# Second expert layer routed through DRAM, gate statistics moved to GpSimd, and a four-deep batch pipeline in the last stage

### What is the reference?

```python
def _L1_attn_ref(x, Wq1, Wk1, Wq2, Wk2, Wv, Wo, gw1, gb1, gw2, gb2, gw3, gb3):
    ...
    attn1 = softmax(q1 @ k1.T * scale); attn2 = softmax(q2 @ k2.T * scale)   # 8 heads of 16, 746 x 746
    gate_in = concatenate([_window_stats(attn1, 2), _window_stats(attn2, 2)])  # mean, std, max, min of each row
    hid = relu(gate_in @ gw1 + gb1)
    hid = relu(hid @ gw2 + gb2)
    alpha = sigmoid(hid @ gw3 + gb3)
    fused = alpha_full * attn1 + (1.0 - alpha_full) * attn2
    ...
    return out @ Wo

def _L1_ffn_ref(x, switch_w, switch_b, expert_w, expert_b):      # E = 16 experts, 128 x 128 each
    ...
    probs = softmax(xf @ switch_w.T + switch_b)
    route_probs = max(probs); routes = argmax(probs)
    pos = (place of the token among all tokens of its expert)
    keep = pos < capacity                                        # capacity = int(1.2 * N / E)
    y = buf @ expert_w[e].T + expert_b[e]
    out = where(keep, y, xf) * route_probs
    return out
h = h + _L1_attn_ref(_layernorm(h), ...)
h = h + _L1_ffn_ref(_layernorm(h), ...)
```

### What was edited?

The dense 16-expert layer is replaced by one that writes the tokens of a batch, sorted by expert, into DRAM (an indirect DMA from GpSimd). Tile e holds the first 128 tokens of expert e; up to 5 further tiles hold what is over, and their expert weights are fetched by number. The 21 tiles are loaded, transposed, multiplied with one expert each (the bias as a second matmul), stored to DRAM, and gathered back into token order. The row statistics move from VectorE in the third stage to GpSimd in the second, four steps at a time, in four parts, one in each step. The gate network of batch 0 runs among the last attention steps. The third stage becomes 11 iterations without a loop; in iteration i the engines work on the gates of batch i+1, the fusion of batch i, the routing of batch i-1, the experts of batch i-2 and the output of batch i-3. Buffers for the second expert layer and an image of its weights are written to DRAM in the first stage.

```diff
+NV = L // P
+NJ1 = E1 + NV
+NG1 = -(-NJ1 // 4)
...
-def third_part(run, fori):
-    run(0, 0, True, False)
-    run(1, 1, True, True)
-    run(2, 0, True, True)
-    with fori(1, B // 2 - 1) as g:
-        run(2 * g + 1, 1, True, True)
-        run(2 * g + 2, 0, True, True)
-    run(B - 1, (B - 1) % 2, True, True)
-    run(B, B % 2, False, True)
...
+FUSE = {
+    "fuse": (5, 7, 0, 0, 0),
+    "wo": (8.6, 0, 11.5, 14.5, 0),
+    "x4n": (0, 0, 16.5, 0, 0),
+}
+ROUTE = {
+    "x4t": (0.5, 2, 0, 0, 0),
+    "route": (3, 5.5, 5, 0, 0),
+    "pick": (8, 0, 6.5, 0, 0),
+    "rank": (0, 0, 9, 10.8, 0),
+    "tiles": (0, 0, 10.5, 0, 0),
+    "rest": (0, 0, 0, 15.9, 0),
+    "keep": (0, 0, 13.9, 0, 0),
+    "y0": (0, 0, 18.5, 0, 0),
+    "rows": (0, 0, 0, 0, 26.5),
+    "weights": (0, 0, 0, 0, 30),
+}
+END = {
+    "gather": (0, 0, 0, 0.5, 0),
+    "mix": (0, 0, 20.5, 0, 24),
+}
+FFN1 = (6, 7, 0, 0, 8)
+FFN1_STEP = 1.9
+def third_plan(engine, i):
+    out = []
+    for kind, items, b in (("end", END, i - 3), ("route", ROUTE, i - 1), ("fuse", FUSE, i), ("gates", GATES, i + 1)):
+        out += [(at[engine], kind, x, b) for x, at in items.items()] * (0 <= b < B)
+    out += [(FFN1[engine] + FFN1_STEP * n, "ffn", x, i - 2) for n, x in enumerate(ffn1_pieces())] * (0 <= i - 2 < B)
+    return [(kind, x, b) for _, kind, x, b in sorted(out, key=lambda item: item[0])]
...
+def third_part(engine, run):
+    for i in range(B + 3):
+        run(third_plan(engine, i))
...
+            def prepare_experts():
+                sp.wait_ge(s["wb_stored"], 16)
+                sp.wait_ge(s["nat_sb"], N_NAT + 1)
+                sp.dma_start(wb_dram[:, :, 0:C].rearrange("e d f -> d e f"), w_nat[:, FRONT_NAT:, :]).then_inc(s["wb_stored"], 16)
+                sp.wait_ge(s["ex_split"], 1)
+                sp.dma_start(wb_dram[:, 0:PARTS, C:BW],
+                             ex_parts[:, :, :].rearrange("e a c -> e (a c)").bitcast(F32).rearrange("e (a c) -> e a c", a=PARTS)
+                             ).then_inc(s["wb_stored"], 16)
+                for dst in xs1_dram:
+                    sp.dma_start(dst.rearrange("(n p) c -> p n c", p=P),
+                                 hid2[:, 0:C].unsqueeze(1).to_broadcast((P, NJ1, C))).then_inc(s["xs1_zeroed"], 16)
...
+            def load_weights(b, j):
+                need(sp, s["up1_ps"], NJ1 * b)
+                settle(sp, s["sp_passed"])
+                e = sp.value_load(eid1[0:1, NV * b + j:NV * b + j + 1], min_val=0, max_val=E1 - 1)
+                sp.dma_start(wb[:, E1 + j, :], wb_dram[bass.ds(e, 1), :, :].rearrange("a d f -> d (a f)")).then_inc(s["wv_ready"], 16)
+            def third(kind, item, b):
+                if item == "weights":
+                    sp.wait_ge(s["eid1_sb"], b + 1)
+                    for j in range(NV):
+                        load_weights(b, j)
+                elif item == "rows":
+                    need(sp, s["turn1_ps"], NG1 * b)
+                    sp.wait_ge(s["scattered1"], 16 * NT * (b + 1))
+                    for i, (j, k) in enumerate(LOADS1):
+                        sp.dma_start(xs1[:, j:k, :], xs1_dram[b % 2][j * P:k * P, :].rearrange("(n p) c -> p n c", p=P)
+                                     ).then_inc(xs1_loaded[i], 16)
+                elif kind == "ffn" and item[0] == "up":
+                    g = item[1]
+                    n = len(group1(g))
+                    sp.wait_ge(s["out1_sb"], NG1 * b + g + 1)
+                    need(sp, s["gathered1"], 16 * NT * (b - 1))
+                    sp.dma_start(ys1_dram[b % 2][4 * g * P:(4 * g + n) * P, :].rearrange("(n p) c -> p n c", p=P),
+                                 ys1[(NG1 * b + g) % 3][:, 0:n * C].rearrange("p (n c) -> p n c", c=C)).then_inc(ys1_stored[g % 3], 16)
...
+            for n in range(PE_LAG):
+                if n == 2:
+                    pe.wait_ge(s["row_exp"], NT * STEPS)
+                if n in (2, 5, 8, 11):
+                    gates(("feat", "g1", "g2", "g3")[(n - 2) // 3], 0)
+                behind(BODIES, n)
+            weighted_values(BODIES - 1, SLOTS - 1, NT - 2)
+            turn_o(BODIES - 1, SLOTS - 1)
...
+                elif kind == "ffn" and item[0] == "turn":
+                    g = item[1]
+                    pe.wait_ge(xs1_loaded[4 * g >= LOADS1[1][0]], 16 * (b + 1))
+                    need(pe, s["turn1_sb"], NG1 * b + g)
+                    for j in group1(g):
+                        last = nc.tensor.transpose(ps[:, 6, (j % 4) * P:(j % 4 + 1) * P], xs1[:, j, :], ident[:, :])
+                    last.then_inc(s["turn1_ps"], 1)
+                elif kind == "ffn" and item[0] == "up":
+                    g = item[1]
+                    pe.wait_ge(s["turn1_sb"], NG1 * b + g + 1)
+                    need(pe, s["out1_sb"], NG1 * b + g)
+                    pe.wait_ge(s["wb_ready"], 16)
+                    if group1(g)[-1] >= E1:
+                        pe.wait_ge(s["wv_ready"], 16 * NV * (b + 1))
+                    for j in group1(g):
+                        o = ps[:, 7, (j % 4) * P:(j % 4 + 1) * P]
+                        nc.tensor.matmul(o, xs1_t[(NG1 * b + g) % 2][:, (j % 4) * P:(j % 4 + 1) * P], wb[:, j, 0:C], start=True, stop=False)
+                        nc.tensor.matmul(o, ones_bf[0:PARTS, :], wb[0:PARTS, j, C:BW].bitcast(BF16),
+                                         start=False, stop=True).then_inc(s["up1_ps"], 1)
...
+            def window_stats(g, part):
+                c = Chain(pool, s["stats_step"], STATS_OPS * g + STATS_AT[part])
+                these = bass.ds(g * SLOTS, SLOTS)
+                if part == 0:
+                    pool.wait_ge(s["o_copied"], SLOTS * (g + 1))
+                    settle(pool, s["pool_passed"])
+                    st = stat_all[:, these, :].rearrange("p j (q t) -> p j q t", t=NT)
+                    c.mark(nc.gpsimd.tensor_copy(sum_g[:, :, :], o_all[:, these, :].rearrange("p j (t v) -> p j t v", v=VD)[:, :, :, HD]))
+                    c.mark(nc.gpsimd.tensor_copy(sq_g[:, :, :], st[:, :, 1, :]))
+                    c.link(nc.gpsimd.tensor_copy(low_g[:, :, :], st[:, :, 2, :]))
+                    c.mark(nc.gpsimd.tensor_tensor(flat(inv_g), flat(sum_g), minus_one[:, 0:1].to_broadcast((P, SLOTS * NT)), ALU.pow))
+                    return
...
+                elif part == 2:
+                    c.mark(nc.gpsimd.tensor_tensor(flat(low_g), flat(low_g), flat(inv_g), ALU.mult))
+                    c.mark(nc.gpsimd.tensor_tensor(flat(var_g), flat(var_g), quarter[:, 0:1].to_broadcast((P, SLOTS * NT)), ALU.pow))
...
+                    nc.gpsimd.tensor_copy(feat_all[:, :, these, :], feat_g[:, :, :, :]).then_inc(s["feat_ready"], 1)
...
+                    if slot == SLOTS - 1:
+                        if not first:
+                            window_stats(g - 1, 0)
+                    elif not (isinstance(g, int) and g < 2):
+                        window_stats(g - 2, slot + 1)
...
+            def scatter1(b, tiles):
+                pool.wait_ge(s["pos1_sb"], b + 1)
+                pool.wait_ge(s["xs1_zeroed"], 32)
+                for loaded in xs1_loaded:
+                    need(pool, loaded, 16 * b)
+                for t in tiles:
+                    nc.gpsimd.indirect_dma_start(out=xs1_dram[b % 2], out_offset=bass.IndirectOffsetOnAxis(ap=pos_all[0:ROWS[t], b, t:t + 1], axis=0),
+                                                 in_=x4[b % 2][0:ROWS[t], t, :], in_offset=None).then_inc(s["scattered1"], 16)
+            def third(kind, item, b):
+                if item == "wo":
+                    norm("x4", b)
+                elif item == "rank":
+                    scatter1(b, range(0, WT))
+                elif item == "rest":
+                    scatter1(b, range(WT, NT))
+                elif item == "gather":
+                    need(pool, s["y_sb"], b)
+                    for stored in ys1_stored:
+                        pool.wait_ge(stored, 16 * NG1 // 3 * (b + 1))
+                    for t in range(NT):
+                        nc.gpsimd.indirect_dma_start(out=gath1[0:ROWS[t], t, :], out_offset=None, in_=ys1_dram[b % 2],
+                                                     in_offset=bass.IndirectOffsetOnAxis(ap=pos_all[0:ROWS[t], b, t:t + 1], axis=0)
+                                                     ).then_inc(s["gathered1"], 16)
...
-                c.mark(nc.vector.tensor_copy(sum_p[:, :, :], weighted(b)[:, :, :, HD]))
-                c.mark(nc.vector.tensor_copy(sq_p[:, :, :], st[:, :, 1, :]))
-                c.link(nc.vector.tensor_copy(low_p[:, :, :], st[:, :, 2, :]))
-                c.link(nc.vector.tensor_scalar(sum_p[:, :, :], sum_p[:, :, :], 0.5, None, ALU.max))
-                c.link(nc.vector.reciprocal(inv_s[:, :, :], sum_p[:, :, :]))
...
-                    dve.wait_ge(s["bias_ps"], b + 1)
-                    c.link(nc.vector.tensor_tensor(as_pair(y[parity][:, :, :]), as_pair(y[parity][:, :, :]), pair(1), ALU.add))
```

(174 more changed lines are left out.)

359 lines of the change are left out of this document (171 added, 188 removed), and 3 rows, old and new, of the table s.

### What does the profiler show before the change?

One profiled execution on the slowest core, in us unless ns is written; L12 is line 12 of the kernel. 1 busy time (PEld: TensorE's weight loads), 2 busy tenths in 40 slices (PEclk: granted clock), 3 DMA queues, 4 the chain that ended last, 5 costly groups with the idle time before them and its releaser, 6 DMA issues.

```text
span 2349.6 us, 45036 instructions
## 1 busy us (share of the span) xinstructions
PE 1790.2 (76%) x10824; PEld 880.8 (37%) x10824; DVE 1895.2 (81%) x3806; ACT 1615.2 (69%) x3249; POOL 721.8 (31%) x1298
## 2 busy tenths in 40 slices
PE   5888888745877888788877888788877737777776
PEld 4777878631222222222222222222222223333333
DVE  4356555547999999999999999999999537776777
ACT  2344444435999999999999999999999602222222
POOL 1234433311222222222222222222222254454552
PEclk7899999975999999999999999999999757887888
DMA  2467776742111111111111111111111000000000
GB/s 72 140 167 208 208 203 187 212 110 45 31 31 31 29 29 31 31 30 29 30 31 31 29 29 31 31 30 29 29 31 31 6 1 7 7 7 8 7 7 14
DMA packets 176061, 132.07 MB, mean 56 GB/s; under 512 B 44432, under 2 KB 162648, under 8 KB 175992
## 3 DMA queue, kind: packets, MB, share of 16 engines
q1 hardware_dynamic: 156024, 106.30, 16.3%
q10 hardware_dynamic: 16384, 18.89, 3.8%
q0 software_dynamic: 3584, 6.12, 0.8%
HBM read 98.38 MB, written 32.78 MB: 56 GB/s over the span
## 4 chain that ended last, share of the span: by engine, by line
ACT 30%; PE 27%; issue 24%; DVE 9%; POOL 6%; ACTq 3%; DMA 1%; SPq 0%; POOLq 0%; DVEq 0%
ACT x_t L1156 9%; PE ps L879 7%; PE ps L859 6%; ACT xr_t L1156 6%; ACT rest L1147 3%; ACT x L1147 3%; POOL pw_out L1414 3%; ACT xf_t L1156 3%; PE ps L997 2%; ACT h_cur L1161 2%; PE ps L682 2%; PE ps L782 2%; PE ps L846 1%; POOL xs_dram L1314 1%; ACTq L1118 1%
## 5 line engine op out<-in xcount | busy, mean ns | idle before, releaser
L1633 DVE TENSOR_REDUCE stat<-ps 128x1 f32<-128x746 f32 x768 | 700.8, 913 | 6.7 <-PE ps L846 6.7
L859 PE MATMUL ps<-parts 99*128 99x373 bf16 (+1 forms) x1536 | 391.6, 337 | 140.4 <-ACT x_t L1156 61.7
L846 PE MATMUL ps<-parts 96*128 96x373 bf16 (+1 forms) x1536 | 390.6, 337 | 136.4 <-ACT rest L1147 59.5
L879 PE MATMUL ps<-x_t,v_head 128*17 128x373 f32 (+1 forms) x1536 | 316.3, 490 | 0.0
L1156 ACT ACTIVATE x_t<-ps 128x746 f32<-128x746 f32 x384 | 307.8, 802 | 8.1 <-PE ps L859 8.1
L1377 POOL CAST mp<-stat 128x6 bf16<-128x6 f32 x128 | 24.0, 188 | 868.3 <-DVE stat L1633 868.3
L846 PEld LDWEIGHTS ps<-parts 96*128 96x128 bf16 (+1 forms) x1536 | 107.7, 110 | 470.5 <-ACT xin L1147 120.3
L859 PEld LDWEIGHTS ps<-parts 99*128 99x128 bf16 (+1 forms) x1536 | 107.8, 109 | 386.1 <-ACT x_t L1156 166.0
L1147 ACT ACTIVATE xin<-ps,stat 128x746 f32<-128x746 f32 x192 | 171.0, 891 | 11.0 <-DVE stat L1633 9.9
L1399 POOL TENSOR_TENSOR stat<-stat,plus_half 128x6 f32<-128x6 f32 x128 | 170.6, 1333 | 15.1 <-POOL mp L1387 7.1
L1639 DVE TENSOR_REDUCE stat<-x_t 128x1 f32<-128x746 f32 x192 | 174.3, 908 | 0.0
(11 more groups left out here) (270 smaller groups left out, 3269.2 us busy)
## 6 DMA issues: line engine op xcount, KB each, us to landing
arena<-in_L_ffn_w SPq DMA_DIRECT2D x176, 256.0 KB, 3.6
parts<-parts_dram SPq DMA_DIRECT2D x896, 24.0 KB, 1.7
parts_dram<-parts ACTq DMA_DIRECT2D x256, 72.0 KB, 2.2
parts<-parts_dram SPq DMA_DIRECT2D x128, 72.0 KB, 1.8
max_dram<-mp_t SPq DMA_DIRECT2D x512, 1.1 KB
parts<-parts_dram SPq DMA_DIRECT2D x128, 48.0 KB, 1.7
arena<-xs_dram SPq DMA_DIRECT2D x16, 256.0 KB, 2.9
ys_dram<-arena SPq DMA_DIRECT2D x16, 256.0 KB, 3.1
```

The costliest lines, as they stand in the source:

```text
L846: last = nc.tensor.matmul(ps[0:m, 2 * (t % 2) + r, 0:W], q_st[slot][0:SK, c0:c0 + m], k_st[slot][0:SK, r * PITCH:r * PITCH + W], start=Tru ...
L859: last = nc.tensor.matmul(ps[0:m, 4 + r, 0:W], k_st[slot][0:STACK, c0:c0 + m], q_st[slot][0:STACK, r * PITCH:r * PITCH + W], start=True, s ...
L879: last = nc.tensor.matmul(ps[c:c + VD, bank, 0:W], v_head[slot // 2][0:m, k, :], e_ring[n_slot(slot, k)][0:m, r, 0:W], start=(kt == 0), st ...
L1633: nc.vector.tensor_reduce(stat[slot][:, 0, t:t + 1], ps[:, 2 * (t % 2):2 * (t % 2) + 2, 0:W], XY_AXES, ALU.max, negate=True).then_inc(s["n ...
```

### What were the times without the change?

| | |
|---|---|
| Time, median of 3 runs | 2353.9 us (2348.48 to 2357.05) |
| Profiled execution: its own time, and its span | 2351.4 us, 2349.6 us |
| VectorE busy over the span | 1895.2 us (81%) |
| TensorE busy | 1790.2 us (76%) |
| ScalarE busy | 1615.2 us (69%) |
| GpSimd busy | 721.8 us (31%) |
| HBM read, written | 98.38 MB, 32.78 MB |
| TensorE clock granted, mean | 0.915 of full speed |

### What happened to the run time?

Change in run time: -7.2%.

The changed kernel takes 2186.4 us (median of 4 runs, 2178.13 to 2187.27) against 2354.4 us for the kernel before on the same chip; the ratio is 0.9282, with a 95% interval from 0.9253 to 0.9310.

The account below looks back on a forecast made before the run. A VectorE-TensorE chain was taken to bound the third stage before, about 32 us per full iteration after. The sum 2354 - 174 + 15 = 2195 us was given as 2200 us, range 2135 to 2280 us.

Parts of the forecast that it names:

- a chain shared by VectorE and TensorE: Third stage before the change: the kernel waits on this chain, about 54.7 us per batch.
- about 32 us for a full iteration: Third stage after the change: expected length of each of seven full iterations, together 224 us.
- the 30 or more and the 18 to 24: Third stage, work per batch: TensorE may take 30 us or more, VectorE 18 to 24 us.
- a clock near 0.50: Third stage: TensorE clock assumed for its work, taken from the stretch from 1860 us.
- its way to a slower kernel: Third stage: scatter to gather run serially, iterations stay at 50 us or more; near 2430 us, chance of slower 0.03.
- The stage as a sum: Third stage from 1871 us to the end: 305 us against 479 us, saving 174 us.
- The power of batch 0: Ahead of the third stage: costs 15.6 us with every other engine nearly idle.
- Nothing for the attention stage: Attention stage: statistics add some 16 us per four-step body on GpSimd, taken by its idle time, so nothing is counted.
- the 10 to 15 us for 4 MB more of stores: First stage: extra stores at 143 GB/s take up to 29 us, partly hidden, so 10 to 15 us are added.
- The 15 us for loading 21 tiles: Third stage: loading costs some 15 us per batch, by 2.9 us per 256 KB load, spread over a pipeline.

### Why was the prediction right in the sum, and where its terms were off?

The main cause of the measured gain is that four batches run side by side through a layer that sorts its tokens, which brings a batch in the last stage from 54.7 to 31.5 us and the time from the first batch's fusion to the end from 443 to 300 us. It takes both halves. The sorted layer with two batches side by side, as the kernel before had them, took 2337 us, 447 us of it from the first fusion on; with one batch at a time the kernel took 2536 us. And with the dense layer TensorE had 40.9 us of work per batch (busy time from 1981.5 to 2036.2 us), so at the clock of that stretch (0.81) no order could have brought it to 31.5 us; this second half was read from the trace and not run. Not run either were a three-deep order and the move of the statistics by itself, so the gain isn't divided among the layer, the statistics and the depth.

*What bounds the kernel.* The prediction said that a chain shared by VectorE and TensorE bounds the third stage before, which rests on the trace alone, and that TensorE's work would bound it after, at about 32 us for a full iteration. Three full iterations of the changed kernel, between the routing matmuls of successive batches (window, length, then busy time of TensorE, weight loads, VectorE, ScalarE, GpSimd, clock, DMA share, GB/s):

```profile
1975.88:2006.99 31.11, 28.05 (x150) 20.93 (x150) 18.79 (x76) 10.38 (x19) 13.64 (x13) 0.77 0.51 149
2006.99:2037.97 30.98, 27.92 (x150) 20.75 (x150) 18.99 (x76) 10.37 (x19) 13.65 (x13) 0.78 0.48 141
2037.97:2068.91 30.94, 27.87 (x150) 20.62 (x150) 18.79 (x76) 10.38 (x19) 13.65 (x13) 0.78 0.50 145
```

TensorE's 28 us and VectorE's 19 us answer to the 30 or more and the 18 to 24 that were forecast. For TensorE this was luck in part: the prediction took a clock near 0.50, and it was 0.77 to 0.78. With one batch at a time, at a clock of 0.52, the same 150 matmuls held TensorE 38.6 us, more than the whole forecast iteration of 32 us. The work was taken too small and the clock too low. That TensorE sets the period was tried: with the 4.8 us of bias matmuls left out the period fell to 29.1 us and the kernel took 2151.3 us. But it fell by 2.4 and not by 4.8 us. By the chain of waits of that run the loop of store, gather, scatter, mix and next store sets the 29.1 us, and the prediction had only named such a loop as its way to a slower kernel. That way is real: with one batch at a time the same work took 82 us per batch, and the kernel 2535.6 us.

*The stage as a sum.* Predicted were 17 and 25 us for the first two iterations, seven of 32 us, and 25 and 14 us for the last, 305 us from 1871 us on; the profile ends 305.3 us after that, 6.5 of which are a later start. That the sum came out this close was luck, as the errors cancelled. From the first fusion to the last there are 188.5 us (predicted 17 + 25 + 5 x 32 = 202), since the second and third iterations took 21.3 and 24.5 us from fusion to fusion where 25 and 32 were forecast. From the last fusion to the end there are 111.9 us (predicted 32 + 32 + 25 + 14 = 103). In the drain the chain of waits is still mostly TensorE's, and its clock falls; without the bias matmuls, at a clock of 0.66 instead of 0.56, the drain took 95.5 us. The drain isn't the same in every trace: with the same third stage it took 119.3 us where only the gates of batch 0 were put back behind the attention, and 116.7 us where only the zero stores were moved. Two of its stretches in the changed kernel:

```profile
2056.00:2086.00 30.00, 26.81 (x149) 20.34 (x147) 18.79 (x76) 9.37 (x18) 13.56 (x14) 0.77 0.52 152
...
2116.00:2146.00 30.00, 26.03 (x90) 17.44 (x89) 1.66 (x6) 6.42 (x12) 7.24 (x8) 0.50 0.47 138
```

*The start of the stage.* The power of batch 0, 15.6 us with the other engines idle, was counted into the saving, the gate network among the last attention steps was not sized by itself. The time between the last attention reduction and the first fusion fell by 37.0 us, of which the trace of the kernel before gives 20.4 to the statistics of batch 0 (power included) and 9.4 to its gate network. The other 7.2 us the prediction didn't have: the rest of the attention behind the last reduction took 24.6 us at a TensorE clock of 0.50 before, and 17.5 us at 1.00 in the changed kernel. With the gate network of batch 0 put back behind the attention the kernel took 2201.9 us, 15.5 us more; its trace shows the clock near 0.50 and the 24.6 us again, so only about 9 us of this are the gates'.

*Nothing for the attention stage.* The prediction sized the statistics at 16 us per four steps and let GpSimd's idle time take them. GpSimd's two powers in 1000 to 1300 us of the changed kernel (count, busy us, mean ns):

```profile
L1485 POOL TENSOR_TENSOR inv_g<-sum_g,minus_one 128x24 f32<-128x24 f32 x8 | 33.3, 4160 | 0.6
L1504 POOL TENSOR_TENSOR var_g<-var_g,quarter 128x24 f32<-128x24 f32 x7 | 29.1, 4164 | 0.0
```

They are 8.3 us per body; GpSimd's busy time in the 1150 us grew by 348 us, or 348 x 40.6 / 1150 = 12.3 us per body of four steps, and the 128 attention steps, from the first to the last start, took 1288.4 us as before. The Trainium skill, GPSIMD Engine Reference, Key points, says that GpSimd shares its SBUF interfaces with VectorE, with contention for VectorE's instructions of two SBUF inputs or in a 2-port mode. The traces agree in part: VectorE's reductions of PSUM blocks there have one input, and their mean went from 913 to 918 ns only, while the fusion's sum of two SBUF tiles was slowed before, for the seven batches where GpSimd added side sums at the same time, and isn't after. But it isn't slowed beside a GpSimd power either: at 1892.61 us it took 0.96 us within one of 4.17 us. The sum before, then after (ns, least, median, most):

```profile
L1724 DVE TENSOR_TENSOR xf<-xf,x x8: 957/1361/1366, 1906.5 to 2280.6; 128x768 f32<-128x768 f32 x8
```

```profile
L1875 DVE TENSOR_TENSOR xf<-xf,x x8: 957/958/959, 1876.0 to 2064.4; 128x768 f32<-128x768 f32 x8
```

*The step that failed* is the 10 to 15 us for 4 MB more of stores in the first stage: it measured 6.5 us, and 6.5 to 8.9 us over the five traces of kernels with this first stage. The share of the DMA engines only rose from 0.53 to 0.55 over the first 650 us, which fits with most of the bytes going into idle time. With the zero stores moved to the attention stage (2190.5 us in one run) the first attention step came back by 2.7 us (up to 5.1 against the latest of those traces), and the attention steps lost 6.7 us, so the zeros lay better where the change put them. What the rest of the later start is stays open. The 15 us for loading 21 tiles, scaled from a 256 KB load, was too much as well: 13 tiles (832 KB) land in 6.3 us, where the estimate would give 9.4; it was off the bounding engine and cost the sum nothing.

### What carries over to other kernels?

A layer that trades arithmetic for a way through DRAM is to be costed twice: by the work of the busiest engine, and by its latency from end to end divided by the number of batches in flight. Here the work was 28 us and the way 82 us. Four batches in flight took 31.5 us each, near the work. Two took 50 to 58 us, no better than the dense layer's 54.7 and more than 82 / 2 = 41, so here the quotient alone came out too low. When one limit is cut, look for the next: the loop through DRAM stood 2.4 us below TensorE's, and only 2.4 of the 4.8 us that the bias matmuls cost in a full iteration came back when they were left out.

### What did the runs show of the hardware?

TensorE ran at its lower level, 1.2 GHz (0.50), from 2116 to 2146 us although it was busy 26.0 of 30 us, and at 1.00 over 1150 us of the attention stage, busy 922.6. The Trainium skill, TensorE: Matmul & The Clock Gate, What's actually happening, has the clock throttled by default and released by activity. The falls with long waits agree (with one batch at a time, busy 38.6 of 81.9 us, the clock was 0.52), the drain does not bear it out by the busy time of the profile. What differed there is the kind of work, only the products, biases and transposes of the sorted layer; this wasn't tried by itself. The last attention steps ran at either level with the same kind of work: from 1855 to 1870 us the clock was 0.50 before, with TensorE busy 12.3 us, and 1.00 in the changed kernel, busy 11.9 us.

One indirect transfer of up to 128 rows held GpSimd about 1 us, whichever way it went (one full iteration, 1975.88 to 2006.99 us):

```profile
L1583 POOL DMA_INDIRECT xs_dram<-h_cur,pos_all x6 | 6.4, 1069 | 1.7 <-issue 1.7
L1598 POOL DMA_INDIRECT xin<-ys_dram,pos_all x6 | 5.9, 976 | 17.9 <-DMA ys_dram<-v_all 16.4 <-issue 1.5
```
